# Softplus limit folded into VectorE's product, token statistics on ScalarE, gates one step later, the last softplus steps in halves

## Chip, cores and metric

One core of one Trainium2 chip. The metric is the device time of one execution in microseconds (us).

## What is computed

Sixteen sequences of 375 frames with 128 features pass a token layer, a two-directional state-space layer and a layer of 64 experts, of which four are used per token. The change lies in the state-space layer. Cut to what matters, with L = 371 tokens, 256 model channels, E = 512 inner channels (four chunks m of 128) and 16 states n:

```python
h = relu(windows(x) @ W + b) * scale + shift              # tokens
u = rmsnorm(layernorm(h))                                 # both need mean and variance of each token
xc, z = split(u @ inproj)
xc = silu(causal_conv(xc))                                # 4 taps
dt = softplus(xdbl[:, :64] @ dtw + dtb);  B, C = the rest of xdbl = xc @ xproj
h_n[t] = exp(dt[t] * A_n) * h_n[t-1] + dt[t] * xc[t] * B_n[t]      # for each of 16 states
y = sum over n of h_n * C_n, + xc * D;  y = y * silu(z);  out = rmsnorm(y @ outproj + residual)
```

Forward and backward (time reversed) directions are added. The softplus is written as max(x,0) + log(1+e), e = exp(-|x|), and log(1+e) in two ranges: above LOG_T = 1/32 by ScalarE's logarithm ("big"), below it by a cubic without constant term in min(e, LOG_T) ("small"): min(e, LOG_T) * (square(a * min(e, LOG_T) + b) + c).

## The kernel before

The program `tower` (lines 90 to 1053) runs 32 units one after the other: the forward and the backward direction of each sequence. Even units are forward, odd ones backward; a loop of 15 rounds holds an odd and the even unit behind it, with the first and the last unit outside. A unit has SS = 32 steps: 16 states for the first pair of chunks (p = 0, chunks 0 and 1), then 16 for the second (p = 1). The experts' program follows and is untouched.

In step s of a unit the engines do, each in its own written order and tied by semaphores:

- ACT (ScalarE), `decay` L623: exp(dt * A_n) of two chunks into PSUM, one step ahead, two buffers; `copy_b` L635: B of an even state to PSUM, two steps ahead.
- DVE (VectorE), `drive` L843 for even states and POOL (GpSimd), `drive` L968 for odd ones: dbx = dt*xc * B; four buffers.
- DVE, `scan` L855: the recurrence over the 742 positions of a chunk pair, into one of four hs buffers. It waits for the drive, the decay, and POOL's weighing four states earlier.
- POOL, `weigh` L978: pr = hs * C, one step later; four buffers, each released by PE.
- PE (TensorE), `add_state` L463: adds pr into the sum y_ps, two steps later. After 16 states DVE's `gate` L871 multiplies y_ps by silu(z), at step T_GATE of the next sixteen (steps 2 and 18). The first `add_state` of the next sixteen waits for it (`y2_done`).

SP (the sync engine's DMA queue) loads B and C in groups of two states as rows spread over 128 partitions (`load_group` L354), each once POOL's products and weighings have released the buffer. Here and there it stores a result or loads the next frames.

Beside this, each unit prepares the next one, at fixed steps (constants F_ for PE's products, T_ for the rest, lines 47 to 55; ACT takes a product one step after PE forms it). All PE products of this work pass through one PSUM tile, `misc`, so each waits for the one before to be taken. Steps 0 to 7: input products, ACT's `take_x`, three DVE convolution taps per chunk (`convolve` L804, at steps 1, 3, 5, 7). Step 8: the two SiLUs on ACT (`silu` L568) with a table load before and after. Steps 10 to 18: the unit before is finished (output product, squares, power, weighting, accumulation), and the projections of dt are made and taken. Then the softplus, on whole tiles of four chunks (1484 columns):

- ACT step 19 `softplus_exp` L597, 20 `softplus_big` L602, 21 `softplus_ln` L611, 23 `square_small` L616
- DVE step 21 `limit` L816, 22 `log1p_big` L826, 24 `log1p_small` L821, 25 `add_dt` L832, 26 `form_dtx` L838

Even units also make the tokens of the next sequence: DVE `take_tokens`, `shift_tokens`, `tokens` L789 at steps 21 to 24 (the last with three small operators, L800 to 802, on the variances and means), POOL `token_power` L988 at step 25, ACT `normalise` L672 (six operators) at step 26, PE's transposes at 28 and 29.

DVE's order within a step, on which the steps above can be followed:

```python
for step in range(SS if own else T_GATE + 1):
    if before and step == T_GATE:
        gate(after(u, -1), 1)
    if own and step == T_GATE + NS:
        gate(u, 0)
    at_u, s = at(u, step + 1)
    if s % 2 == 0 and (own if at_u == u else nxt):
        drive(at_u, s)
    if own:
        scan(u, step)
    if nxt:
        prepare(u, step)
```

ACT copies B, forms the decay of the next step and then does the step's preparing work; POOL weighs the state of the step before, then drives the one two steps on, then does its other work.

Of the kernel before, what the change touches and what calls it, by code (L numbers as in the profile page):

```python
# [25 lines left out]
NS = 16  # L26
# [5 lines left out]
MC = 2  # L32
# [15 lines left out]
F_TOK, F_Z, F_TT = [(19, 20), (22,)], [24, 25, 26, 27], [28, 29]  # L48

T_GATE, T_SILU, T_EVAC, T_POW, T_SCALE, T_WEIGHT, T_ACC, T_MOVE = 2, 8, [10, 13], 14, 15, 16, 17, 18  # L50

T_EXP, T_BIG, T_LN, T_LIMIT, T_SQUARE = 19, 20, 21, 21, 23
T_BIG_V, T_SMALL, T_ADD, T_DTX = 22, 24, 25, 26

T_TAKE, T_SHIFT, T_TOKV, T_TOKQ, T_NORM = [21, 23], [22, 24], 24, 25, 26
# [34 lines left out]
def tower(nc, t, h2_dram, x_dram, rows_dram):  # L90
# [7 lines left out]
    with ctx:  # L98
# [26 lines left out]
        eps_c = sb("eps_c", [128, 4])  # L125
# [68 lines left out]
        sp_min = sem("sp_min")  # L194
# [88 lines left out]
        def released(u, what):  # L283
# [15 lines left out]
            if kind == "tok":  # L299
                return tok_v, q * 13 + (2 + 2 * j)  # L300
# [239 lines left out]
        def _(act):  # L540
# [45 lines left out]
            def softplus_in(u, m):  # L586
# [3 lines left out]
                if m == 0:  # L590

                    if later(due := cnt(p, 1)):
                        act.wait_ge(dt_done, due)
# [8 lines left out]
            def softplus_big(u):  # L602

                p, d = after(u), (u[1] + 1) % 2
                act.wait_ge(sp_a, cnt(p, 4, 1))
# [5 lines left out]
            def softplus_ln(u):  # L611
                p, d = after(u), (u[1] + 1) % 2
                act.wait_ge(sp_a, cnt(p, 4, 2))
                nc.scalar.activation(dtx[d][:, :, :], dtx[d][:, :, :], ACT.Ln, bias=eps_c[:, 1:2]).then_inc(sp_a, 1)

            def square_small(u):  # L616

                p = after(u)
                act.wait_ge(sp_min, cnt(p, 1, 1))
                nc.scalar.activation(spq[:, :, :], spm[:, :, :], ACT.Square, scale=SQUARE[0],  # L620
                                     bias=eps_c[:, 3:4]).then_inc(sp_a, 1)

# [48 lines left out]

            def normalise(u, q):  # L672
# [18 lines left out]
            def prepare(u, step):  # L691
# [69 lines left out]
        def _(dve):  # L761
# [27 lines left out]
            def tokens(u, q):  # L789
                for j, (t0, n) in enumerate(TT):  # L790
                    dve.wait_ge(tok_v, q * 13 + (2 if j < 2 else 4))
                    nc.vector.bn_stats(bn[0:n, j, :], h_new[0:n, j, :]).then_inc(tok_v, 1)
                dve.wait_ge(tok_v, q * 13 + 7)
# [22 lines left out]
            def limit(u):  # L816

                dve.wait_ge(sp_a, cnt(after(u), 4, 2))
                nc.vector.tensor_scalar(spm[:, :, :], spm[:, :, :], LOG_T, None, ALU.min).then_inc(sp_min, 1)  # L819

            def log1p_small(u):  # L821
                p = after(u)
                dve.wait_ge(sp_a, cnt(p, 4, 4))
                nc.vector.scalar_tensor_tensor(spq[:, :, :], spq[:, :, :], SQUARE[2], spm[:, :, :], ALU.add, ALU.mult).then_inc(sp_v, 1)

            def log1p_big(u):  # L826
                p, d = after(u), (u[1] + 1) % 2
                dve.wait_ge(sp_a, cnt(p, 4, 3))
# [3 lines left out]
            def add_dt(u):  # L832
# [926 lines left out]
```

## Time and profile before

| | us |
|---|---|
| median of 3 runs | 3985.31 (3982.57 to 3985.57) |
| the profiled execution | 3982.04 |
| its span, first to last instruction | 3980.2 |
| first and last state scan of the tower | 149.2 to 3273.8 |

The profile is one execution. The tower's state loop fills the span from 150 to 3275 us; what lies behind belongs to the experts. DVE, ACT, POOL, PE and SP run side by side, so a busy share over the whole span says little: a unit has stretches in which different engines set the pace. The tables of waits name who was waited for; a timeline gives start and duration of each instruction (an `x2` is two of them in a row) and in brackets the idle time ahead of it with what ended it. Ends and starts of neighbours overlap by some 0.05 to 0.1 us. The stretch looked at is one round of the loop in the middle of the tower, an odd unit (1626.75 to 1721.49) and the even one behind it (to 1823.01).

### The profile page before, as it was taken

Reading aid. Unit: us, or ns where it says so; the run is one execution under the profiler, and the core shown is the slowest. Engines: PE = TensorE matmul, PEld = TensorE weight load, DVE = VectorE, ACT = ScalarE, POOL = GpSimd, SP = SyncE. Lnnn points to the kernel's source line nnn. Section 1 sums busy time; section 2 is a strip of 40 time slices with the busy share of each in tenths; the row PEclk is TensorE's granted clock in tenths of the full one; section 3 lists DMA queues with packets and bytes.
Section 4 is the critical chain, followed back from the end, with each engine's and each line's share of the span. In section 5 each row is a group of like instructions: output and inputs, shape, how many; then the busy total and the mean of one; then the engine's idle time right before and its main releaser. Section 6 shows DMA issues by size and latency. Waiting matters only on the chain. (4 is left out here: it accounts for less than half of the span.)

```text
span 3980.2 us, 51719 instructions
## 1 busy us (share of the span) xinstructions
PE 2949.4 (74%) x10332; PEld 1800.3 (45%) x10332; DVE 3328.6 (84%) x4225; ACT 2371.8 (60%) x4671; POOL 3281.4 (82%) x2057
## 2 busy tenths in 40 slices
PE   1687877778777787877877787777878772446986
PEld 1344444444444444444444444444444441335775
DVE  1599898999999999999999999989999975884566
ACT  0566666666666666666666666666666651114765
POOL 4489898989898989898999999999999993762476
PEclk9799999999999999899999999999899995557999
DMA  1243434343434343434343434343434337325898
GB/s 60 93 148 125 150 131 145 130 152 127 150 132 148 128 147 134 148 127 148 127 148 130 152 129 146 129 146 129 148 127 153 128 115 258 105 93 173 277 326 290
DMA packets 234154, 591.77 MB, mean 149 GB/s; under 512 B 21569, under 2 KB 147282, under 8 KB 233682
## 3 DMA queue, kind: packets, MB, share of 16 engines
q1 hardware_dynamic: 215890, 540.58, 39.1%
q0 software_dynamic: 18048, 49.31, 3.9%
q14 instruction: 202, 1.65, 0.1%
q8 instruction: 14, 0.23, 0.0%
HBM read 518.45 MB, written 104.77 MB: 157 GB/s over the span
## 5 line engine op out<-in xcount | busy, mean ns | idle before, releaser
L985 POOL TENSOR_TENSOR pr<-hs,grp 128x742 f32<-128x742 f32 x1024 | 1859.9, 1826 | 272.3 <-DVE hs L869 268.9
L869 DVE TENSOR_TENSOR_SCAN hs<-da,dbx 128x744 f32<-128x744 f32 x1024 | 1715.8, 1693 | 105.7 <-ACT da L631 56.1
L471 PE MATMUL y_ps<-pr,ident 128*128 128x371 f32 x4096 | 1517.5, 503 | 208.1 <-POOL pr L985 171.6
L631 ACT ACTIVATE da<-dt,neg_a 128x370 f32<-128x370 f32 x2048 | 1082.0, 561 | 748.3 <-DVE hs L869 737.1
L471 PEld LDWEIGHTS y_ps<-pr,ident 128*128 128x128 f32 x4096 | 794.0, 200 | 809.5 <-POOL pr L985 289.1
L975 POOL TENSOR_TENSOR dbx<-dtx,grp 128x742 f32<-128x742 f32 x512 | 858.9, 1678 | 56.5 <-DVE dtx L841 56.5
L442 PE MATMUL misc<-u_t,w_in 128*128 128x371 f32 x1024 | 446.5, 565 | 267.7 <-DVE xc L814 150.2
L852 DVE TENSOR_TENSOR dbx<-dtx,b_ps 128x742 f32<-128x742 f32 x512 | 463.5, 905 | 52.1 <-ACT b_ps L641 52.0
L442 PEld LDWEIGHTS misc<-u_t,w_in 128*128 128x128 f32 x1024 | 205.8, 216 | 485.3 <-DVE xc L814 210.9
L641 ACT ACTIVATE b_ps<-grp 128x371 f32<-128x371 f32 x512 | 241.1, 471 | 201.4 <-DVE dbx L852 126.8
L1699 POOL DMA_INDIRECT h_all<-y_dram,taken x188 | 187.3, 996 | 174.5 <-SPq L1315 105.2
L422 PE MATMUL misc<-tokw,x_t 128*128 128x256 f32 (+1 forms) x510 | 151.6, 455 | 158.8 <-DVE hr_new L787 89.9
L814 DVE SCALAR_TENSOR_TENSOR xc<-misc,vec,xc 128x368 f32<-128x368 f32 (+2 forms) x384 | 228.5, 595 | 37.8 <-ACT xc L556 28.8
L1687 POOL DMA_INDIRECT x_dram<-hn_all,pos x188 | 184.2, 980 | 83.5 <-issue 56.6
L422 PEld LDWEIGHTS misc<-tokw,x_t 128*128 128x128 f32 (+1 forms) x510 | 113.2, 226 | 197.9 <-DVE hr_new L787 99.8
L1410 PE MATMUL up_ps<-hn_t,h_all 128*128 128x128 f32 x1008 | 164.8, 286 | 33.4 <-ACT h_all L1485 24.9
L491 PE MATMUL misc<-w_out,y 128*128 128x256 f32 (+1 forms) x768 | 183.1, 381 | 0.0
L819 DVE TENSOR_SCALAR spm<-spm 128x1484 f32<-128x1484 f32 x32 | 157.4, 4917 | 19.9 <-ACT dtx L609 19.9
L876 DVE TENSOR_TENSOR y<-y_ps,sz 128x742 f32<-128x742 f32 x64 | 59.2, 926 | 119.7 <-PE y_ps L471 119.7
L1410 PEld LDWEIGHTS up_ps<-hn_t,h_all 128*128 128x128 f32 x1008 | 132.7, 192 | 56.5 <-DVE hn_t L1631 37.6
L491 PEld LDWEIGHTS misc<-w_out,y 128*128 128x128 f32 (+1 forms) x768 | 143.8, 187 | 23.1
L1418 PE MATMUL dn_ps<-h_all,at 128*128 128x256 f32 x504 | 151.5, 382 | 0.9 <-ACT at L1466 0.8
(147 smaller groups left out, 3464.6 us busy)
## 6 DMA issues: line engine op xcount, KB each, us to landing
grp<-rows_dram SPq DMA_DIRECT2D x512, 742.0 KB, 4.0
x_dram<-in_zeros SPq DMA_DIRECT2D x15, 2176.0 KB, 12.6
h_all<-x_dram SPq DMA_DIRECT2D x84, 384.0 KB, 5.4
y_dram<-h_all SPq DMA_DIRECT2D x84, 384.0 KB
w_all<-in_experts SPq DMA_DIRECT2D x8, 2048.0 KB, 20.8
h_all<-h_dram SPq DMA_DIRECT2D x46, 128.0 KB
out<-h_all SPq DMA_DIRECT2D x46, 128.0 KB, 4.7
h_all<-h_dram SPq DMA_DIRECT2D x3, 1536.0 KB, 7.3
```

The lines of the kernel that those rows point to most:

```text
L422: nc.tensor.matmul(out, x_t[:, t0 + c:t0 + c + n], tokw[:, c, :], start=(c == 0), stop=False)
L442: mm = nc.tensor.matmul(misc[:, 0:L], w_in[d][:, c, m * 128:(m + 1) * 128], u_t[:, c, :], start=(c == 0), stop=(c == 1))
L471: mm = nc.tensor.matmul(y_ps[:, m, 0:L], ident[:, :], pr[s % NP][:, m, 0:L], start=(n == 0), stop=(n == NS - 1))
L491: mm = nc.tensor.matmul(out, y2[:, m, t0:t0 + n], w_out[d][:, m, :], start=False, stop=(m == EC - 1))
L631: a = nc.scalar.activation(da[s % NA][:, m * LP + 1:m * LP + L], dt_[d][:, MC * p + m, 1 - d:L - d], ACT.Exp, scale=neg_a[d][:, MC * p + m ...
L641: nc.scalar.activation(b_ps[:, 0:L], grp[g % NG][:, 2, :], ACT.Copy).then_inc(b_copied, 1)
L814: nc.vector.scalar_tensor_tensor(x, misc[:, of[0]:of[1]], vec[d][:, m, k:k + 1], x, ALU.mult, ALU.add).then_inc(conv, 1)
L852: nc.vector.tensor_tensor(dbx[s % NX][:, :, d:d + L], dtx[d][:, MC * p:MC * p + MC, :], b_ps[:, None, 0:L].to_broadcast([128, MC, L]), ALU ...
L869: nc.vector.tensor_tensor_scan(o, a, b, 0.0, ALU.mult, ALU.add).then_inc(h_done, 1)
L975: nc.gpsimd.tensor_tensor(dbx[s % NX][:, :, d:d + L], dtx[d][:, MC * p:MC * p + MC, :], grp[g % NG][:, 3, None, :].to_broadcast([128, MC, ...
L985: nc.gpsimd.tensor_tensor(pr[s % NP][:, :, 0:L], hs[s % NH][:, :, d:d + L], grp[g % NG][:, s % 2, None, :].to_broadcast([128, MC, L]), ALU ...
L1410: mm = nc.tensor.matmul(up_ps[p][:, 0:128], wx[k % DEEP][:, c * HX:(c + 1) * HX], xs_t[k % DEEP][:, c, :], start=(c == 0), stop=(c == 1))
```

## The change

The minimum of e and LOG_T is no longer an operator on the whole tile (`limit`). ACT forms the rest, relu(LOG_T - e), at step 22, its square at 23 and adds the cubic's constant (`slope_small`) at 24, and DVE's product takes the minimum as its first operator, at step 25 in place of 24. `add_dt` and `form_dtx` do one chunk pair each: the first at steps 26 and 27 of the unit before, the second at steps 8 and 9 of the unit's own; the drives and decays of state 0 and of state 16 each wait for their half (`dt_done` and `dtx_done` count two per unit). The three small token operators go from DVE (step 24) to ACT (`token_stats`, step 25); POOL's power and ACT's normalisation come one step later (26, 27), PE's transposes at 29 and 30. The gates move from steps 2 and 18 to 3 and 19. The semaphores' counts follow; of the diff, counts, constants and set-up that say no more are cut.

```diff
-F_TOK, F_Z, F_TT = [(19, 20), (22,)], [24, 25, 26, 27], [28, 29]
-T_GATE, T_SILU, T_EVAC, T_POW, T_SCALE, T_WEIGHT, T_ACC, T_MOVE = 2, 8, [10, 13], 14, 15, 16, 17, 18
-T_EXP, T_BIG, T_LN, T_LIMIT, T_SQUARE = 19, 20, 21, 21, 23
-T_BIG_V, T_SMALL, T_ADD, T_DTX = 22, 24, 25, 26
-T_TAKE, T_SHIFT, T_TOKV, T_TOKQ, T_NORM = [21, 23], [22, 24], 24, 25, 26
+F_TOK, F_Z, F_TT = [(19, 20), (22,)], [24, 25, 26, 27], [29, 30]
+T_GATE, T_SILU, T_EVAC, T_POW, T_SCALE, T_WEIGHT, T_ACC, T_MOVE = 3, 8, [10, 13], 14, 15, 16, 17, 18
+T_EXP, T_BIG, T_LN, T_REST, T_SQUARE, T_SLOPE = 19, 20, 21, 22, 23, 24
+T_BIG_V, T_SMALL, T_ADD, T_DTX = 22, 25, [26, 8], [27, 9]
+T_TAKE, T_SHIFT, T_TOKV, T_STAT, T_TOKQ, T_NORM = [21, 23], [22, 24], 24, 25, 26, 27
...
             def softplus_ln(u):
                 p, d = after(u), (u[1] + 1) % 2
-                act.wait_ge(sp_a, cnt(p, 4, 2))
+                act.wait_ge(sp_a, cnt(p, 6, 2))
                 nc.scalar.activation(dtx[d][:, :, :], dtx[d][:, :, :], ACT.Ln, bias=eps_c[:, 1:2]).then_inc(sp_a, 1)
+            def rest_of_limit(u):
+                nc.scalar.activation(spq[:, :, :], spm[:, :, :], ACT.Relu, scale=-1.0, bias=eps_c[:, 4:5]).then_inc(sp_a, 1)
             def square_small(u):
-                p = after(u)
-                act.wait_ge(sp_min, cnt(p, 1, 1))
-                nc.scalar.activation(spq[:, :, :], spm[:, :, :], ACT.Square, scale=SQUARE[0],
+                act.wait_ge(sp_a, cnt(after(u), 6, 4))
+                nc.scalar.activation(spq[:, :, :], spq[:, :, :], ACT.Square, scale=-SQUARE[0],
                                      bias=eps_c[:, 3:4]).then_inc(sp_a, 1)
+            def slope_small(u):
+                act.wait_ge(sp_a, cnt(after(u), 6, 5))
+                nc.scalar.activation(spq[:, :, :], spq[:, :, :], ACT.Identity, bias=eps_c[:, 5:6]).then_inc(sp_a, 1)
...
-                if s == 0:
-                    act.wait_ge(dt_done, cnt(u, 1, 1))
+                if n == 0:
+                    act.wait_ge(dt_done, cnt(u, 2, p + 1))
...
+            def token_stats(u, q):
+                act.wait_ge(tok_v, q * 10 + 10)
+                if later(due := q * 2):
+                    act.wait_ge(tok_q, due)
+                nc.scalar.activation(norm_x[:, 0, :], mv[:, :, 1], ACT.Identity, bias=eps_c[:, 0:1])
+                nc.scalar.activation(norm_x[:, 1, :], mv[:, :, 1], ACT.Identity, scale=1.0 + EPS, bias=eps_c[:, 6:7])
+                nc.scalar.activation(minus_mean[:, :], mv[:, :, 0], ACT.Copy, scale=-1.0).then_inc(stat_a, 1)
...
                 for j, (t0, n) in enumerate(TT):
                     nc.vector.bn_aggr(mv[0:n, j, :], bn[0:n, j, :]).then_inc(tok_v, 1)
-                dve.wait_ge(tok_v, q * 13 + 10)
-                nc.vector.tensor_scalar(norm_x[:, 0, :], mv[:, :, 1], 1.0, EPS, ALU.mult, ALU.add).then_inc(tok_v, 1)
-                nc.vector.tensor_scalar(norm_x[:, 1, :], mv[:, :, 1], 1.0 + EPS, EPS * EPS, ALU.mult, ALU.add).then_inc(tok_v, 1)
-                nc.vector.tensor_scalar(minus_mean[:, :], mv[:, :, 0], -1.0, None, ALU.mult).then_inc(tok_v, 1)
...
-            def limit(u):
-                dve.wait_ge(sp_a, cnt(after(u), 4, 2))
-                nc.vector.tensor_scalar(spm[:, :, :], spm[:, :, :], LOG_T, None, ALU.min).then_inc(sp_min, 1)
             def log1p_small(u):
-                p = after(u)
-                dve.wait_ge(sp_a, cnt(p, 4, 4))
-                nc.vector.scalar_tensor_tensor(spq[:, :, :], spq[:, :, :], SQUARE[2], spm[:, :, :], ALU.add, ALU.mult).then_inc(sp_v, 1)
+                dve.wait_ge(sp_a, cnt(after(u), 6, 6))
+                nc.vector.scalar_tensor_tensor(spq[:, :, :], spm[:, :, :], LOG_T, spq[:, :, :], ALU.min, ALU.mult).then_inc(sp_v, 1)
             def log1p_big(u):
                 p, d = after(u), (u[1] + 1) % 2
-                dve.wait_ge(sp_a, cnt(p, 4, 3))
+                dve.wait_ge(sp_a, cnt(p, 6, 3))
                 nc.vector.scalar_tensor_tensor(dt_[d][:, :, :], dtx[d][:, :, :], log_t[:, 0:1], dt_[d][:, :, :],
                                                ALU.subtract, ALU.add).then_inc(sp_v, 1)
...
-            def add_dt(u):
-                p, d = after(u), (u[1] + 1) % 2
-                dve.wait_ge(sp_v, cnt(p, 2, 2))
-                nc.vector.tensor_tensor(dt_[d][:, :, :], dt_[d][:, :, :], spq[:, :, :], ALU.add).then_inc(dt_done, 1)
-            def form_dtx(u):
-                p, d = after(u), (u[1] + 1) % 2
-                dve.wait_ge(dt_done, cnt(p, 1, 1))
-                nc.vector.tensor_tensor(dtx[d][:, :, :], dt_[d][:, :, :], xc[d][:, :, :], ALU.mult).then_inc(dtx_done, 1)
+            def add_dt(u, half_):
+                d, c = u[1] % 2, slice(MC * half_, MC * half_ + MC)
+                dve.wait_ge(sp_v, cnt(u, 2, 2))
+                nc.vector.tensor_tensor(dt_[d][:, c, :], dt_[d][:, c, :], spq[:, c, :], ALU.add).then_inc(dt_done, 1)
+            def form_dtx(u, half_):
+                d, c = u[1] % 2, slice(MC * half_, MC * half_ + MC)
+                dve.wait_ge(dt_done, cnt(u, 2, half_ + 1))
+                nc.vector.tensor_tensor(dtx[d][:, c, :], dt_[d][:, c, :], xc[d][:, c, :], ALU.mult).then_inc(dtx_done, 1)
...
-                if s == 0:
-                    dve.wait_ge(dtx_done, cnt(u, 1, 1))
+                if s % NS == 0:
+                    dve.wait_ge(dtx_done, cnt(u, 2, p + 1))
...
                 for step in range(SS if own else T_GATE + 1):
@@ -911,6 +924,10 @@
                         drive(at_u, s)
                     if own:
                         scan(u, step)
+                    if own and step == T_ADD[1]:
+                        add_dt(u, 1)
+                    if own and step == T_DTX[1]:
+                        form_dtx(u, 1)
                     if nxt:
                         prepare(u, step)
...
-                if s == 1:
-                    pool.wait_ge(dtx_done, cnt(u, 1, 1))
+                if s % NS == 1:
+                    pool.wait_ge(dtx_done, cnt(u, 2, p + 1))
...
             def token_power(q):
-                pool.wait_ge(tok_v, q * 13 + 13)
+                pool.wait_ge(stat_a, q + 1)
```

## Rows read from the trace of the kernel before

**Rows 1.** The page: busy us, share of the span, instructions by engine.

```profile
PE 2949.4 (74%) x10332; PEld 1800.3 (45%) x10332; DVE 3328.6 (84%) x4225; ACT 2371.8 (60%) x4671; POOL 3281.4 (82%) x2057
```

**Rows 2.** Windows of an odd and an even unit: busy us by engine, added up.

```profile
sum 196.26, PE 155.49 PEld 89.54 DVE 178.54 ACT 130.16 POOL 179.07; mean PE 77.75 PEld 44.77 DVE 89.27 ACT 65.08 POOL 89.53
```

**Rows 3.** POOL's waits in the four half units, in order of time.

```profile
POOL pr L985 <- DVE hs L869: 5.3, 5, 1.2
...
POOL pr L985 <- DVE hs L869: 2.8, 2, 2.5
...
POOL pr L985 <- DVE hs L869: 4.0, 5, 1.0
...
POOL pr L985 <- DVE hs L869: 4.6, 4, 2.5
POOL scales L994 <- DVE minus_mean L802: 0.3, 1, 0.3
```

**Rows 4.** DVE's limit and small operator by line: ns min/median/max, whole execution.

```profile
L819 DVE TENSOR_SCALAR spm<-spm x32: 932/4990/5253, 134.1 to 3155.2; 128x1484 f32<-128x1484 f32 x32
...
L800 DVE TENSOR_SCALAR norm_x<-mv x17: 168/1767/1779, 84.1 to 3171.7; 128x3 f32<-128x3 f32 x17
```

**Rows 5.** DVE's timeline, steps 18 to 27, odd, one row even: start, duration, idle.

```profile
1674.74 0.93 DVE L876 TENSOR_TENSOR y<-y_ps,sz 128x742 f32<-128x742 f32 x1 [3.73 <-PE y_ps L471]
...
1683.67 4.89 DVE L819 TENSOR_SCALAR spm<-spm 128x1484 f32<-128x1484 f32 x1
...
1690.10 1.73 DVE L829 SCALAR_TENSOR_TENSOR dt<-dtx,log_t,dt 128x1484 f32<-128x1484 f32 x1
...
1707.07 3.29 DVE L869 TENSOR_TENSOR_SCAN hs<-da,dbx 128x744 f32<-128x744 f32 x2
...
1787.00 2.89 DVE L829 SCALAR_TENSOR_TENSOR dt<-dtx,log_t,dt 128x1484 f32<-128x1484 f32 x1
```

**Rows 6.** POOL's timeline across the limit.

```profile
1684.55 1.76 POOL L975 TENSOR_TENSOR dbx<-dtx,grp 128x742 f32<-128x742 f32 x1
1686.26 1.51 POOL L985 TENSOR_TENSOR pr<-hs,grp 128x742 f32<-128x742 f32 x1
1690.25 3.20 POOL L985 TENSOR_TENSOR pr<-hs,grp 128x742 f32<-128x742 f32 x1 [2.48 <-DVE hs L869]
```

**Rows 7.** DVE's operators with two SBUF inputs by line: ns min/median/max.

```profile
L824 DVE SCALAR_TENSOR_TENSOR spq<-spq,spm x32: 1687/1696/2404, 137.4 to 3173.5; 128x1484 f32<-128x1484 f32 x32
...
L841 DVE TENSOR_TENSOR dtx<-dt,xc x32: 1669/1672/1703, 140.9 to 3180.8; 128x1484 f32<-128x1484 f32 x32
```

**Rows 8.** ACT's groups in this pair of units: busy us, mean ns, idle.

```profile
L631 ACT ACTIVATE da<-dt,neg_a 128x370 f32<-128x370 f32 x128 | 67.7, 561 | 47.2 <-DVE hs L869 46.4
...
L620 ACT ACTIVATE spq<-spm,eps_c 128x1484 f32<-128x1484 f32 x2 | 3.0, 1516 | 0.0
...
L677 ACT ACTIVATE hr_new<-hr_new,shifts,scales 128x256 f32<-128x256 f32 (+1 forms) x3 | 1.6, 588 | 0.0
...
L689 ACT ACTIVATE ss<-ss,eps_c 128x3 f32<-128x3 f32 x2 | 0.6, 296 | 0.1
```

**Rows 9.** POOL's timeline at the power, even unit.

```profile
1798.16 2.63 POOL L994 TENSOR_TENSOR scales<-norm_x,half 128x6 f32<-128x6 f32 x1 [0.33 <-DVE minus_mean L802]
```

**Rows 10.** PE's timeline ahead of the gate of step 18.

```profile
1672.48 0.89 PE L460 MATMUL misc<-xp,w_r 128*128 128x371 f32 x2
1673.21 1.41 PE L471 MATMUL y_ps<-pr,ident 128*128 128x371 f32 x4
```

**Rows 11.** POOL's weighing by line: one of its waits, whole execution.

```profile
  PE y_ps L471: 2.1, 4
```

**Rows 12.** Timeline of ACT and DVE at the two SiLUs, steps 8 to 10.

```profile
1646.24 1.28 ACT L572 ACT_TABLE_LOAD   x1
...
1650.33 1.28 ACT L576 ACT_TABLE_LOAD   x1
...
1652.72 1.71 DVE L869 TENSOR_TENSOR_SCAN hs<-da,dbx 128x744 f32<-128x744 f32 x1 [1.77 <-ACT da L631]
```

More of the change, by code:

```diff
@@ L124, in tower @@
         skip = [sb(f"skip{d}", [128, EC, 128]) for d in range(2)]
-        eps_c = sb("eps_c", [128, 4])
+        eps_c = sb("eps_c", [128, 7])
         log_t = sb("log_t", [128, 1])
@@ L193, in tower @@
         sp_v = sem("sp_v")
-        sp_min = sem("sp_min")
+        stat_a = sem("stat_a")
         sync_go = sem("sync_go")
@@ L299, in released @@
             if kind == "tok":
-                return tok_v, q * 13 + (2 + 2 * j)
+                return tok_v, q * 10 + (2 + 2 * j)
             return uT_done, q * 2 + (j + 1)
@@ L590, in softplus_in @@
                 if m == 0:
-                    if later(due := cnt(p, 1)):
+                    if later(due := cnt(p, 2)):
                         act.wait_ge(dt_done, due)
@@ L604, in softplus_big @@
                 p, d = after(u), (u[1] + 1) % 2
-                act.wait_ge(sp_a, cnt(p, 4, 1))
+                act.wait_ge(sp_a, cnt(p, 6, 1))
                 if later(due := cnt(u, SS)):
@@ L706, in prepare @@
                     softplus_ln(u)
+                if step == T_REST:
+                    rest_of_limit(u)
                 if step == T_SQUARE:
                     square_small(u)
+                if step == T_SLOPE:
+                    slope_small(u)
+                if u[1] % 2 == 0 and step == T_STAT:
+                    token_stats(u, batch(u, 1, 1))
                 if u[1] % 2 == 0 and step == T_NORM:
@@ L742, in _ @@
                 nc.scalar.activation(neg_a[d][:, :, :], vec[d][:, :, TAPS + 3:NV], ACT.Exp).then_inc(setup_a, 1)
+            token_stats(PROLOGUE, 0)
             normalise(PROLOGUE, 0)
@@ L779, in shift_tokens @@
             def shift_tokens(u, q, j):
-                dve.wait_ge(tok_v, q * 13 + (1 + 2 * j))
+                dve.wait_ge(tok_v, q * 10 + (1 + 2 * j))
                 if j == 0:
@@ L790, in tokens @@
                 for j, (t0, n) in enumerate(TT):
[L791 removed]
+                    dve.wait_ge(tok_v, q * 10 + (2 if j < 2 else 4))
                     nc.vector.bn_stats(bn[0:n, j, :], h_new[0:n, j, :]).then_inc(tok_v, 1)
[L793 removed]
+                dve.wait_ge(tok_v, q * 10 + 7)
                 dve.sem_inc(stats_go, 1)
@@ L891, in prepare @@
                         tokens(u, q)
-                if step == T_LIMIT:
-                    limit(u)
                 if step == T_BIG_V:
@@ L897, in prepare @@
                     log1p_small(u)
-                if step == T_ADD:
-                    add_dt(u)
-                if step == T_DTX:
-                    form_dtx(u)
+                if step == T_ADD[0]:
+                    add_dt(after(u), 0)
+                if step == T_DTX[0]:
+                    form_dtx(after(u), 0)
             def unit(u, before=True, own=True, nxt=True):
@@ L929, in _ @@
             nc.vector.memset(eps_c[:, 2:3], -LOG_T)
-            nc.vector.memset(eps_c[:, 3:4], SQUARE[1])
+            nc.vector.memset(eps_c[:, 3:4], SQUARE[0] * LOG_T + SQUARE[1])
+            nc.vector.memset(eps_c[:, 4:5], LOG_T)
+            nc.vector.memset(eps_c[:, 5:6], SQUARE[2])
+            nc.vector.memset(eps_c[:, 6:7], EPS * EPS)
             nc.vector.memset(eps_c[:, 1:2], 1.0 + LOG_T).then_inc(setup_v, 1)
```

## The prediction, made before the changed kernel had run

> I call VectorE DVE, ScalarE ACT, TensorE PE and GpSimd POOL, and number a unit's steps 0 to 31.
>
> **What bounds the kernel now.** I read the page's busy times first [rows 1]: over the whole span DVE and POOL are nearly level, so the stage must be looked at by itself. The busy times of one odd and one even unit together, at half span [rows 2], show the level inside the tower: of 196.26 us for the pair DVE works 178.54 and POOL 179.07, ACT only 130.16. Neither is the bound all the time. POOL's waits, taken in the two halves of each unit [rows 3], say where it loses time: always to DVE's scan, 5.3 and 4.0 us beside the convolutions (steps 1 to 10), 2.8 and 4.6 (and 0.3 before the power) beside the softplus (steps 21 to 27). In between POOL runs without a gap and DVE waits for it. So the unit is a chain that swaps sides, tied by rings of four buffers: what DVE saves counts only where POOL has run dry, and what POOL is spared counts elsewhere.
>
> Why POOL runs dry at the softplus is seen in the limit. It takes 0.93 us where POOL does nothing yet and 4.99 in the median [rows 4]. In DVE's timeline [rows 5] it starts at 1683.67 and ends at 1688.56; in POOL's [rows 6] a product and a weighing go through meanwhile, the last ends at 1687.77, and 0.8 us later the limit is done. It waits until POOL has nothing left, and POOL then idles 2.48 us for the next scan. The small normalisation operator shows the same wait: 0.17 alone, 1.77 in the loop [rows 4]. A DVE operator with two SBUF inputs behaves otherwise: it waits for the running POOL instruction (2.89 us instead of 1.73) [rows 5] and holds up POOL's next, 3.20 instead of 1.51 [rows 6].
>
> The Trainium skill (SBUF — State Buffer, Who interferes with whom) says that a two-port VectorE operator and a GpSimd one exclude each other for one whole instruction, in order of issue. By that the limit would wait for one POOL instruction, and be worth, as an estimate, 1.76 + 0.93 = 2.7 us to DVE. The trace has 4.99, with more than one passing, and I go by the trace. The same section says that an operator with two SBUF inputs contends too; here the trace agrees (3.20 against 1.51), and it speaks against splitting such operators.
>
> **The change, part by part**, against the profiled execution (3982.04 us; the median is 3.3 above it, and I give the result on the median).
>
> 1. The limit goes. Its min moves into the product, which stays one operator with two SBUF inputs; its present form takes 1.70 in the median and 2.40 at most [rows 7]. I cost the min at nothing, with bounds of 0 and 0.7. DVE's side from the gate of step 18 to scan 27 was 32.3 us in the odd unit (1674.74 to 1707.07) [rows 5], and is about 24.2 without the limit (4.8 from start to start), the halves (2 x 0.85) and scan 18, which goes ahead (1.6), or 26 with waits for POOL; POOL's nine steps take 9 x 2.5 and up to four stalls of 1.5, 28. So POOL no longer runs dry there. What comes back is its idle time: 2.8 us per odd, 4.6 per even unit [rows 3].
>
> 2. ACT takes a rest and a slope, each like the square, 1.52 us [rows 8]. One such operator per step in steps 19 to 24, with the decay's two of 0.56 and 0.2 for half a copy of B, makes up to 2.8 us per step, 2.6 where their ends overlap. POOL needs 1.72 + 1.72 + 1.5 to 1.72 for two steps, 2.5 to 2.6 each, and its stalls by DVE on top. Ahead of its decays ACT stood idle for 47.2 us in this pair, nearly all for scans [rows 8], and that hides the two; if the cover fails ACT paces these steps (rival a). Ahead of the first unit nothing hides them: 3.0 us more there, less the halves left out, 1.7: about one us, once.
>
> 3. Statistics by ACT: DVE is rid of 1.77 + 0.3 us per even unit, ACT gets three of 0.3 [rows 8], in its idle time. The 0.3 us that POOL waited for them go [rows 3]. The powers start one step later and POOL reaches them with work in hand, so ACT stands at the normalisation (six operators, 3.0 us [rows 8]) until POOL's 2.63 are over [rows 9], some 5 us, and scans 29 and 30 are late. Behind the power POOL has three weighings and two products in hand, 8.7 us; normalise, copy, decay and scan need 3.0 + 1.4 + 1.7 = 6.1. So this costs nothing, with 2.6 us to spare; each us beyond them would cost 16. The transposes move one step, and the last is taken at step 31, ahead of the first input product that PE makes behind older state sums anyway. SP issues nothing earlier or later in its queue; its group loads wait for POOL's weighings, as now.
>
> 4. Gates one step later. The gate at step 18 waited 3.73 us for PE, where the 16th sum stands behind the last projection of dt (1672.48, then 1673.21) [rows 10]. One scan now goes ahead of it, 1.6 us less wait on DVE. POOL is busy then, so this counts only as cover for part 1. PE's next sum waits for the gate; POOL waits for PE 2.1 us in all now [rows 11], and its ring leaves 2.7 to 4.5 us. Nothing.
>
> 5. Halves. Half of add and dtx moves to steps 8 and 9 of the own unit, where DVE stands 1.77 us for the decay behind the two SiLUs and their table loads [rows 12]. Two halves of 0.85 (1.67 whole [rows 7]) fit there; if they did not, DVE's 1.7 us would cost 53 in 31 units. POOL is held up 1.5 us by them, at a place where it would have waited 1.0 to 1.2 for scan 10. So 1.5 us of stall leaves POOL's busy stretch and about 0.5 is added here: 1.0 gained per unit. Two more instructions per unit, 0.1 us on DVE, are hidden.
>
> 6. What comes with it. Without the drain POOL enters the convolutions with more work in hand: 0.3 us behind the loop's branch, 0.9 in the other unit, mean 0.6. Against that: in even units the small product fell beside the power, and now holds up a weighing (1.45, of which 0.75 returns where a half falls beside the power): 0.7. And with POOL always running each two-input operator of DVE may wait up to 1.76 for it; six per unit instead of four, mostly under the backlog, 0.4 per unit taken, bounds 0 and 1.8.
>
> The sum, with 16 even and 15 odd units that prepare another: 16 x (4.6 + 0.3) + 15 x 2.8 = 120; halves 31; backlog 19; small product -11; two-input waits -12. Together 147 us, and 3985 - 147 = **3838**. By the first rule cited from the Trainium skill, DVE would get back 2.3 us less per limit, and the sum would be some 71 less, an estimate.
>
> **Rivals.** (a) ACT paces steps 19 to 24, or its late decays do: the backlog does not build and POOL still waits between the softplus operators. Then only the 2.48 us return: 31 x 2.48 - 23 = 54, 3931. For it: up to 2.8 against POOL's 2.6; against: POOL's stalls make its steps 2.8 to 3.2. 14%. (b) Only one POOL instruction and its own time, 1.76 + 0.93 of the 4.99, are the limit's doing; the other 2.3 would be lost to some later wait of DVE. Then 31 x 2.3 = 71 of the sum stay away: 76, 3909. Against it: POOL idles 2.48 us right behind the limit [rows 6]. 8%. It is the case that the rule of the Trainium skill above would make. (c) The gates cost more: PE's sums of the next sixteen start a step later, and POOL's ring of four fills. If POOL stands for one scan, drive and copy per gate, 3.3 us, 63 gates cost 208, and 3985 - 147 + 208 = 4046. It decides as soon as POOL's wait passes 147 / 63 = 2.3 us per gate. Against it: 2.1 us of such waits now, and a scan between gate and need. 5%. (d) POOL is the bound through and through and its wait only moves to the lag limit: 3980, no change. Against: 17 us of idle time per pair [rows 3]. 5%. (e) The larger backlog also covers half of the waits at the convolutions, 3 us per unit: 3838 - 45 to 93, about 3770. 9%.
>
> **How the numbers follow.** The forecast, 3800 to 3875, has 59%. From 3785 to 3932 the forecast, (a), (b) and part of (e) are inside, and 2 in 10 out. A change below 0.2% (8 us) cannot be told from none. Faster: forecast, a, b, e, 0.90; same 0.05; slower 0.05.
>
> **What would show it.** Right: POOL's waits for scans between steps 11 and 31 gone, its idle time at the convolutions 2 to 4 us per unit and none before weighing 10; no DVE operator over 3 us; the add and dtx halves of steps 8 and 9 ahead of a shorter wait for the decay; DVE idle more than now, POOL's share near 97% of a unit. Wrong: waits of POOL for scans at steps 22 to 30 (a), for PE's sums behind the gates (c), or DVE's wait for the decay grown at step 29 until POOL idles too.

## The result, and the profile after

The changed kernel takes **3953.03 us** (median of 4 runs, 3948.11 to 3955.63), the kernel before 3983.94 beside it (4 runs, 3980.67 to 3985.57). The ratio is 0.9922, 95% interval 0.9905 to 0.9939. So it is 31 us faster, 0.8%: clear of the spread between runs, but a fifth of the 147 that were forecast, and 3953 lies above the range of 3785 to 3932.

The page's busy line [as rows 1]; the profiled execution has a span of 3952.1 us:

```profile
PE 2909.6 (74%) x10332; PEld 1788.2 (45%) x10332; DVE 3351.9 (85%) x4209; ACT 2471.8 (63%) x4786; POOL 3235.2 (82%) x2057
```

POOL works 46 us less than before, DVE 23 us more, with 16 instructions fewer. Windows of an odd and the even unit behind it, busy us of each engine, and their sum [as rows 2]:

```profile
1611.25:1707.31 96.06, 74.74 (x216) 42.25 (x214) 89.86 (x71) 65.48 (x120) 85.62 (x52) 0.93 0.44 151
1707.31:1805.54 98.23, 78.37 (x256) 46.63 (x256) 90.03 (x78) 70.63 (x131) 90.02 (x54) 0.97 0.37 130
sum 194.29, PE 153.12 PEld 88.88 DVE 179.90 ACT 136.11 POOL 175.64; mean PE 76.56 PEld 44.44 DVE 89.95 ACT 68.06 POOL 87.82
```

The pair takes 194.29 us instead of 196.26; 15.5 pairs of 1.97 make up the 31 us. But POOL was busy 179.07 of them and now 175.64: its work shrank by 3.4 us and its idle time **grew** by 1.5, from 17.2 to 18.7. POOL's waits in the four half units say where (us, times, longest) [as rows 3]:

```profile
POOL pr L1005 <- DVE hs L884: 4.5, 4, 1.9
...
POOL pr L1005 <- DVE hs L884: 4.8, 3, 4.1
POOL rms L1042 <- ACT ss L707: 1.1, 1, 1.1
...
POOL pr L1005 <- DVE hs L884: 3.0, 3, 1.3
...
POOL pr L1005 <- DVE hs L884: 5.0, 3, 4.1
```

At the convolutions the waits fell, from 5.3 and 4.0 to 4.5 and 3.0. At the softplus, where they were to go, they rose in the odd unit from 2.8 to 4.8, and are 5.0 in the even one, where they were 4.6 and 0.3 for the token statistics. One wait of 4.1 us makes most of each. A wait of 1.1 us for the squares (`rms`) is new in this unit; over the whole execution that wait is 24.0 us in place of 15.4.

Min, median and max in ns of DVE's two softplus products and the halves of add [as rows 4 and 7]:

```profile
L843 DVE SCALAR_TENSOR_TENSOR dt<-dtx,log_t,dt x32: 1764/7282/7956, 135.6 to 3126.3; 128x1484 f32<-128x1484 f32 x32
...
L838 DVE SCALAR_TENSOR_TENSOR spq<-spm,spq x32: 1678/1694/2767, 140.2 to 3142.1; 128x1484 f32<-128x1484 f32 x32
...
L850 DVE TENSOR_TENSOR dt<-dt,spq x64: 899/906/6812, 141.9 to 3179.2; 128x742 f32<-128x742 f32 x64
```

The big operator took 1.73 us in odd units and 2.89 in even ones before [rows 5], and takes 7.28 in the median now. The small one and the halves are at their own 1.69 and 0.91 in the median. The big one in DVE's timeline, odd unit: start us, duration, idle before [as rows 5]:

```profile
1660.95 0.93 DVE L891 TENSOR_TENSOR y<-y_ps,sz 128x742 f32<-128x742 f32 x1 [1.83 <-PE y_ps L471]
...
1670.86 7.94 DVE L843 SCALAR_TENSOR_TENSOR dt<-dtx,log_t,dt 128x1484 f32<-128x1484 f32 x1
1678.72 0.91 DVE L867 TENSOR_TENSOR dbx<-dtx,b_ps 128x742 f32<-128x742 f32 x1
...
1685.21 2.75 DVE L838 SCALAR_TENSOR_TENSOR spq<-spm,spq 128x1484 f32<-128x1484 f32 x1
```

And POOL's across it [as rows 6]:

```profile
1670.59 1.76 POOL L995 TENSOR_TENSOR dbx<-dtx,grp 128x742 f32<-128x742 f32 x1
1672.30 3.23 POOL L1005 TENSOR_TENSOR pr<-hs,grp 128x742 f32<-128x742 f32 x2
1675.47 1.77 POOL L995 TENSOR_TENSOR dbx<-dtx,grp 128x742 f32<-128x742 f32 x1
1681.33 3.35 POOL L1005 TENSOR_TENSOR pr<-hs,grp 128x742 f32<-128x742 f32 x2 [4.09 <-DVE hs L884]
```

Lay one on the other. Big starts at 1670.86, while POOL's product of 1670.59 runs. Two weighings and one more product follow (1672.30 to 1677.24). Then big gets its turn: 1.6 us later, about its own time, it is done (1678.80). POOL stands 4.09 us for the scan queued behind big. It is the picture of the limit in [rows 5] and [rows 6], with four POOL instructions in place of three, and a longer operator.

What did go as forecast: the halves at steps 8 and 9, in DVE's timeline,

```profile
1728.36 0.90 DVE L850 TENSOR_TENSOR dt<-dt,spq 128x742 f32<-128x742 f32 x1
...
1731.63 1.50 DVE L856 TENSOR_TENSOR dtx<-dt,xc 128x742 f32<-128x742 f32 x1
1733.05 1.69 DVE L884 TENSOR_TENSOR_SCAN hs<-da,dbx 128x744 f32<-128x744 f32 x1
```

stand where DVE waited 1.77 us for the decay [rows 12]; the scan at 1733.05 no longer waits, and over the whole execution DVE's scans wait 6.2 us for decays in place of 56.1. POOL's weighings of the same stretch

```profile
1728.52 2.37 POOL L1005 TENSOR_TENSOR pr<-hs,grp 128x742 f32<-128x742 f32 x1 [0.88 <-DVE hs L884]
1730.85 1.50 POOL L995 TENSOR_TENSOR dbx<-dtx,grp 128x742 f32<-128x742 f32 x1
1732.30 4.29 POOL L1005 TENSOR_TENSOR pr<-hs,grp 128x742 f32<-128x742 f32 x2
```

are held up (2.37, and 4.29 for two), and none waits ahead of the one for scan 10. The gate of step 18 waits 1.83 us for PE instead of 3.73 [rows 5, 10]. ACT, which was to have room, has it; its idle time ahead of its decays, by the page:

```profile
L639 ACT ACTIVATE da<-dt,neg_a 128x370 f32<-128x370 f32 x2048 | 1081.2, 561 | 479.6 <-DVE hs L884 449.4
```

is nearly all for scans. It does not pace these steps.

### The profile page after: what moved, and what is told of

Its sections match the earlier page's. It is cut to its first block and busy times, and to the rows that moved or that the text cites. A ratio compares the mean times of both kernels' runs of the same rounds, so it can differ in the third digit from the quotient of the medians.

```text
span 3952.1 us, 52031 instructions
## 1 busy us (share of the span) xinstructions
PE 2909.6 (74%) x10332; PEld 1788.2 (45%) x10332; DVE 3351.9 (85%) x4209; ACT 2471.8 (63%) x4786; POOL 3235.2 (82%) x2057
## 5 line engine op out<-in xcount | busy, mean ns | idle before, releaser
L1005 POOL TENSOR_TENSOR pr<-hs,grp 128x742 f32<-128x742 f32 x1024 | 1835.1, 1804 | 285.5 <-DVE hs L884 282.7
L995 POOL TENSOR_TENSOR dbx<-dtx,grp 128x742 f32<-128x742 f32 x512 | 849.3, 1659 | 57.9 <-DVE dtx L856 57.9
L442 PE MATMUL misc<-u_t,w_in 128*128 128x371 f32 x1024 | 431.6, 549 | 336.5 <-DVE xc L833 121.8
L843 DVE SCALAR_TENSOR_TENSOR dt<-dtx,log_t,dt 128x1484 f32<-128x1484 f32 x32 | 236.3, 7384 | 21.5 <-ACT dtx L614 21.5
L491 PE MATMUL misc<-w_out,y 128*128 128x256 f32 (+1 forms) x768 | 196.1, 401 | 0.0
L422 PE MATMUL misc<-tokw,x_t 128*128 128x256 f32 (+1 forms) x510 | 122.4, 388 | 81.0 <-DVEq L970 68.5
L460 PE MATMUL misc<-xp,w_r 128*128 128x371 f32 x256 | 108.9, 507 | 55.5 <-ACT spm L595 54.9
L422 PEld LDWEIGHTS misc<-tokw,x_t 128*128 128x128 f32 (+1 forms) x510 | 94.9, 189 | 111.5 <-DVEq L970 68.5
```

The source lines that it names most:

```text
L442: mm = nc.tensor.matmul(misc[:, 0:L], w_in[d][:, c, m * 128:(m + 1) * 128], u_t[:, c, :], start=(c == 0), stop=(c == 1))
L491: mm = nc.tensor.matmul(out, y2[:, m, t0:t0 + n], w_out[d][:, m, :], start=False, stop=(m == EC - 1))
L843: nc.vector.scalar_tensor_tensor(dt_[d][:, :, :], dtx[d][:, :, :], log_t[:, 0:1], dt_[d][:, :, :], ALU.subtract, ALU.add).then_inc(sp_v, 1)
L995: nc.gpsimd.tensor_tensor(dbx[s % NX][:, :, d:d + L], dtx[d][:, MC * p:MC * p + MC, :], grp[g % NG][:, 3, None, :].to_broadcast([128, MC, ...
L1005: nc.gpsimd.tensor_tensor(pr[s % NP][:, :, 0:L], hs[s % NH][:, :, d:d + L], grp[g % NG][:, s % 2, None, :].to_broadcast([128, MC, L]), ALU ...
```

## The experiments

An operator of DVE and one of POOL are said here to share a port if one of them waits while the other runs; of DVE's these are above all the softplus operators. The theory tested from here on is called **first in line** (the expectations call it the drain theory): whichever of them comes first once POOL has work in hand waits until POOL has run out of it. The operators behind it find POOL waiting, and look cheap. Removing the limit handed its wait to big. The rival is that form counts, as the prediction read [rows 5]. Gains and losses of runs below are taken from the ratio to the kernel before, measured beside each run.

**One part of the change at a time.** `limit_alone` is the kernel before with min(e, LOG_T) in the small product and ACT's rest and slope:

```diff
-T_EXP, T_BIG, T_LN, T_LIMIT, T_SQUARE = 19, 20, 21, 21, 23
-T_BIG_V, T_SMALL, T_ADD, T_DTX = 22, 24, 25, 26
+T_EXP, T_BIG, T_LN, T_REST, T_SQUARE, T_SLOPE = 19, 20, 21, 22, 23, 24
+T_BIG_V, T_SMALL, T_ADD, T_DTX = 22, 25, 26, 27
```

> The kernel before with the limit part alone (rest, square and slope on ACT at steps 22 to 24, the min in DVE's product at step 25, add and dtx whole at steps 26 and 27; gates at steps 2 and 18 and the token statistics on DVE as before). Drain theory (the first DVE operator on the port shared with POOL waits until POOL has nothing ready, whatever its kind): the wait of the limit passes to the operator of step 22, which takes 5 us or more in place of 2.3; time within 15 us of before. The theory of the prediction (two-input operators wait for one POOL instruction only): no DVE operator over 3 us, faster by 80 to 120 us. Third theory (the limit part gains, the gates take it back): as the second.

4003.23 us, ratio 1.0053 (1.0039 to 1.0068): slower, by 21, a little more than the 15 that the drain theory allowed. Its big operator, ns min/median/max:

```profile
L834 DVE SCALAR_TENSOR_TENSOR dt<-dtx,log_t,dt x32: 1762/7294/7529, 135.5 to 3178.5; 128x1484 f32<-128x1484 f32 x32
```

So the change of owner needs nothing of the other three parts. `gates_alone`:

```diff
-T_GATE, T_SILU, ... = 2, 8,
+T_GATE, T_SILU, ... = 3, 8,
```

> The kernel before with the gates at steps 3 and 19 alone. Drain theory: DVE is one scan further ahead at step 21, so POOL's backlog is larger and the limit takes 6 to 7 us in place of 5.0; the gate's wait of 3.7 falls to about 2; time 0 to 20 us faster. Third theory: the later gates cost 80 us or more, seen as waits of POOL for PE.

3988.06 us, ratio 1.0022 (1.0013 to 1.0031), 9 us slower. The limit now takes

```profile
L819 DVE TENSOR_SCALAR spm<-spm x32: 933/5250/5345, 132.9 to 3158.3; 128x1484 f32<-128x1484 f32 x32
```

5.25 in the median, where 4.99 was [rows 4]; 6 to 7 us and a gain were expected. The even units' 5.24 are as before, and the odd ones' rise from 4.9 to 5.3, where one scan more stands ahead of the limit. Whether this is what costs the 9 us is not shown: the execution in the profile is the fastest of twelve, 3979.28 us, and lost nothing. `stats_alone`:

```diff
-T_TAKE, T_SHIFT, T_TOKV, T_TOKQ, T_NORM = [21, 23], [22, 24], 24, 25, 26
+T_TAKE, T_SHIFT, T_TOKV, T_STAT, T_TOKQ, T_NORM = [21, 23], [22, 24], 24, 25, 26, 27
```

> The kernel before with the token statistics on ACT alone (power and normalisation one step later, transposes at 29 and 30). All theories: the 1.77 us operator leaves DVE in even units; faster by at most 16 x 2.1 = 34 us, by nothing if POOL is the slower side there: 5 to 30 us faster.

3986.01 us, ratio 1.0015 (1.0006 to 1.0023): 6 us slower, below the 0.2% that the prediction counts as no change, and not the gain that was expected. `halves_alone`:

```diff
-T_BIG_V, T_SMALL, T_ADD, T_DTX = 22, 24, 25, 26
+T_BIG_V, T_SMALL, T_ADD, T_DTX = 22, 24, [25, 8], [26, 9]
```

> The kernel before with add and dtx in halves alone (steps 25 and 26 of the unit before, 8 and 9 of the own). All theories: DVE gets 1.7 us back per unit in steps 25 and 26 and the halves of steps 8 and 9 lie in the wait for the decay behind the SiLUs: 20 to 45 us faster; POOL's idle time before weighing 10 falls from 1.0 to 1.2 to about 0.1.

3947.28 us, ratio 0.9919 (0.9906 to 0.9932), 32 us faster: as much as the whole change brings. But it is not brought in the same units. From the first scan of a unit to that of the next, the mean of units 1 to 30 is, in us:

| | even units | odd units |
|---|---|---|
| before | 102.2 | 94.4 |
| `limit_alone` | 100.6 | 97.3 |
| `halves_alone` | 101.9 | 92.2 |
| `undo_limit` (below) | 100.4 | 94.2 |
| the whole change | 98.9 | 95.4 |

The halves alone gain in odd units, the whole change in even ones. In `halves_alone` the limit drained POOL in only five of the fifteen odd units, which take 92.9 us each; in the other ten it took 1.15 us, and nine of them take 91.6 to 92.0. One of either kind in DVE's timeline:

```profile
1668.32 1.16 DVE L819 TENSOR_SCALAR spm<-spm 128x1484 f32<-128x1484 f32 x1
...
1859.74 4.92 DVE L819 TENSOR_SCALAR spm<-spm 128x1484 f32<-128x1484 f32 x1
```

So some 9 x 1.2 = 11 us of the gain, an estimate, come from limits that happened not to drain POOL.

**The rest, with the limit's part undone** (`undo_limit`: gates, statistics and halves on the kernel before, the limit at step 21 as it was).

> The changed kernel with the limit part undone (limit on DVE at step 21, square at 23, small at 24, halves at 25, 26 and 8, 9; gates at 3 and 19 and statistics on ACT as changed). If the three other parts add up as measured alone, (9 + 6 - 33 = -18) 3962; then the limit part is worth 9 us inside the change though it cost 21 alone. Drain theory: the limit takes about 5.2 us and POOL waits 2.5 us behind it. If the limit part is what the change loses by, 3930 or less.

3953.3 us, ratio 0.9937 (0.9924 to 0.9951); the whole change has 0.9922 (0.9905 to 0.9939). Inside the change its main part is worth nothing that can be measured, as two effects cancel: by the table it takes 1.5 us off the even units and adds 1.2 to the odd ones. In `undo_limit` the limit takes 5.25 us in the median, and POOL waits 2.48 us behind it in every unit. The parts do not add up: the four alone sum to 21 + 9 + 6 - 32, no gain at all.

**What the wait belongs to.** `no_big` leaves big out of the changed kernel, so the high range of the logarithm is missing from dt:

```diff
-                nc.vector.scalar_tensor_tensor(dt_[d][:, :, :], dtx[d][:, :, :], log_t[:, 0:1], dt_[d][:, :, :],
-                                               ALU.subtract, ALU.add).then_inc(sp_v, 1)
+                dve.sem_inc(sp_v, 1)
```

> The changed kernel without DVE's operator of step 22 (dt misses the high range of the softplus). Drain theory: the next operator on the shared port, the small product of step 25, takes the wait and lasts 4 us or more in place of 1.7 to 2.8; the time falls by at most 31 x 1.6 to 2.5 us, 3875 to 3910. Rival theory (the operator of step 22 is slow by itself, by its operands or by ACT's rest running beside it): no DVE operator over 3 us, POOL's wait at weighing 23 gone, 3953 - 31 x 7 = 3740 to 3840.

3851.29 us, ratio 0.9680 (0.9664 to 0.9696), below the one expectation (3875 to 3910) and above the other (3740 to 3840), so neither has the size. The small product, ns:

```profile
L838 DVE SCALAR_TENSOR_TENSOR spq<-spm,spq x32: 1704/4778/6116, 139.8 to 3033.7; 128x1484 f32<-128x1484 f32 x32
```

takes 4.78 instead of 1.69. It is the next in line, and the wait passed to it, for two or three POOL instructions instead of four.

`limit_two_inputs` asks the question of form directly. It is the kernel before, and only the limit reads SBUF twice:

```diff
-nc.vector.tensor_scalar(spm[:, :, :], spm[:, :, :], LOG_T, None, ALU.min)
+nc.vector.scalar_tensor_tensor(spm[:, :, :], spm[:, :, :], LOG_T, spm[:, :, :], ALU.min, ALU.min)
```

> The kernel before, whole, with its limit given a second SBUF input at the same place: min(min(x, LOG_T), x) instead of min(x, LOG_T), the same values. Only the form of the one operator changes; by itself it should take about 1.7 us instead of 0.93. If place and backlog decide (theory): it waits as the limit did, 4.06 us in the median, so it takes 5.7 to 5.8 us (4.99 before) and POOL still idles 2.5 to 3.3 us behind it; 3985 to 4010 us, ratio 1.000 to 1.007. If the form decides, as the prediction read it (a two-input operator waits for the running POOL instruction alone): 1.7 to 3.4 us, POOL's idle time behind it gone, and the time falls by some 60 to 100 us, to 3880 to 3925.

4002.86 us, ratio 1.0051 (1.0035 to 1.0068). By line, then DVE's timeline, then POOL's, of this run:

```profile
L819 DVE SCALAR_TENSOR_TENSOR spm<-spm x32: 1705/5738/6028, 134.0 to 3177.0; 128x1484 f32<-128x1484 f32 x32
...
1694.22 5.69 DVE L819 SCALAR_TENSOR_TENSOR spm<-spm 128x1484 f32<-128x1484 f32 x1
...
1701.44 1.73 DVE L829 SCALAR_TENSOR_TENSOR dt<-dtx,log_t,dt 128x1484 f32<-128x1484 f32 x1
...
1695.09 1.80 POOL L975 TENSOR_TENSOR dbx<-dtx,grp 128x742 f32<-128x742 f32 x1
1696.80 1.54 POOL L985 TENSOR_TENSOR pr<-hs,grp 128x742 f32<-128x742 f32 x1
1701.60 3.20 POOL L985 TENSOR_TENSOR pr<-hs,grp 128x742 f32<-128x742 f32 x1 [3.25 <-DVE hs L869]
```

With two inputs it waits as with one: 5.74 us in the median, the product and the weighing pass, and POOL idles 3.25 us. Big, one scan on, takes its 1.73: it comes just behind the drain. By form the limit should have taken 1.7 to 3.4 us and the kernel 3880 to 3925: that reading falls, and first in line holds here.

**The port's whole price.** `port_free` replaces all two-input softplus operators of the changed kernel by sums over one input, so dt and dt*xc are not formed (one of four edits shown):

```diff
-nc.vector.tensor_tensor(dt_[d][:, c, :], dt_[d][:, c, :], spq[:, c, :], ALU.add)
+nc.vector.tensor_reduce(junk[:, ...], dt_[d][:, c, :], axis=AX.X, op=ALU.add)
```

> The changed kernel with DVE's six operators with two SBUF inputs (big, small, two halves of add and of dtx) put out of the way of the port: each is a sum over as many elements of one SBUF tile (about 1.6 and 0.85 us of DVE time as before); dt and dt*x are not formed. Drain theory: no DVE operator over 2 us, POOL neither held up (no weighing over 1.8 us) nor dry between steps 11 and 31; per unit 4.1 + 0.7 us of idle time and 5.5 us of stalls return: 3953 - 31 x 9 to 10 = 3640 to 3680. If the port only stalls POOL by the operators' own time and the long operator had another cause, 3953 - 31 x 5.5 = 3780.

3720.45 us, ratio 0.9351 (0.9335 to 0.9366), between the two expectations. By its page,

```profile
PE 2855.5 (77%) x10332; PEld 1756.4 (47%) x10332; DVE 3107.2 (84%) x4209; ACT 2462.7 (66%) x4786; POOL 3103.3 (83%) x2057
```

POOL works 132 us less and DVE 245 us less than in the changed kernel, with as many instructions. From first scan to first scan even units take 91.0 us and odd ones 88.4, in place of 98.9 and 95.4, and behind the first unit POOL's weighings of states 11 to 31 never wait for a scan. The sums take the operators' own time (1.67 to 1.70 us on whole tiles, 0.90 on halves). So sharing the port costs the changed kernel 3953 - 3720 = 233 us by the medians, 227 by the ratios, over 7 per unit. What the prediction wanted back was there to be had, but not by taking one of the users away.

**Less backlog in front of big.** `big_at_23` puts it one step later:

```diff
-T_BIG_V, T_SMALL, T_ADD, T_DTX = 22, 25, [26, 8], [27, 9]
+T_BIG_V, T_SMALL, T_ADD, T_DTX = 23, 25, [26, 8], [27, 9]
```

> The changed kernel with DVE's big one step later, at 23, an odd step, behind whose scan no drive of POOL and DVE follows at once. Drain theory (every ready POOL instruction goes first): three POOL instructions pass instead of four, the operator takes 6.0 to 6.6 us instead of 7.3 to 7.9, POOL then waits 3.3 instead of 4.1 us: 31 x 0.8 = 25, 3915 to 3935. If the wait were a fixed turn of arbitration, no change.

3912.17 us, ratio 0.9832 (0.9818 to 0.9845), 36 us below the change by the ratios. Big, ns:

```profile
L843 DVE SCALAR_TENSOR_TENSOR dt<-dtx,log_t,dt x32: 1765/5470/6132, 135.8 to 3086.7; 128x1484 f32<-128x1484 f32 x32
```

Three POOL instructions pass instead of four, and POOL's wait behind it is 3.26 us instead of 4.09. `four_in_a_row` drains once for all (`T_BIG_V, T_SMALL, T_ADD, T_DTX = 25, 25, [25, 8], [25, 9]`).

> The changed kernel with big, small and the first halves of add and dtx one behind the other at step 25, no wait added. Drain theory: the first takes 6 to 7 us, the other three run in the drained port (1.7, 0.9, 0.9) and hold up no POOL instruction; POOL waits once, about 1.7 + 1.7 + 0.9 + 0.9 + 0.8 + 1.6 - 0.1 = 7.5 us, against 4.1 + 0.9 of waits and 2 to 3 of stalls now: 3945 to 3965, no gain to speak of.

3932.06 us, ratio 0.9885 (0.9869 to 0.9900), better than the 3945 to 3965 that were expected. Big takes

```profile
L843 DVE SCALAR_TENSOR_TENSOR dt<-dtx,log_t,dt x32: 1765/4775/6119, 135.6 to 3115.6; 128x1484 f32<-128x1484 f32 x32
```

in the median (6 to 7 were expected), and the three behind it 1.69, 0.93 and 0.93. The price is in one place: POOL then waits 6.81 us in odd and 3.56 in even units.

**POOL told to stop.** `handover` makes POOL wait for each of the four operators of the changed kernel:

```diff
+if nxt and own and step == 22:
+    pool.wait_ge(sp_v, cnt(after(u), 2, 1))
+if nxt and own and step == 24:
+    pool.wait_ge(sp_v, cnt(after(u), 2, 2))
+if nxt and own and step == 25:
+    pool.wait_ge(dt_done, cnt(after(u), 2, 1))
+if nxt and own and step == 26:
+    pool.wait_ge(dtx_done, cnt(after(u), 2, 1))
```

> The changed kernel, whole, with four waits more on POOL: ahead of weighing 21 for big, of weighing 23 for small, of 24 for the half of add, of 25 for the half of dtx. POOL so leaves the port at a chosen instruction and each operator gets it after at most one or two. Drain theory: big falls from 7.3 us to 1.7 to 3.5, POOL's wait for the scan at weighing 23 (4.1) goes, and the time comes near the sum of the prediction, 3830 to 3880. Rival (POOL is late for these places, so the waits cost nothing and change nothing): 3953 and big still over 6 us. Other rival (POOL comes too early and stands): slower than 3953.

4038.96 us, ratio 1.0160 (1.0139 to 1.0181): slower than the changed kernel, as the second rival had it. Big by line, then POOL's waits:

```profile
L843 DVE SCALAR_TENSOR_TENSOR dt<-dtx,log_t,dt x32: 1752/2133/3059, 135.2 to 3202.8; 128x1484 f32<-128x1484 f32 x32
...
POOL pr L1005 <- DVE spq L838: 135.8, 31, 5.0
...
POOL pr L1005 <- DVE dtx L856: 90.8, 31, 2.9
...
POOL pr L1005 <- DVE dt L843: 55.6, 31, 2.2
...
POOL pr L1005 <- DVE dt L850: 31.1, 31, 1.0
```

Big falls to 2.13 us, so the drain is gone, but POOL pays (135.8 + 90.8 + 55.6 + 31.1) / 31 = 10.1 us per unit: three of the four stops stand two weighings ahead of the scan behind which DVE has the operator (weighing 23 waits for the small product, which follows scan 25), so DVE has two scans to do while POOL stands. `one_stop` keeps one, with the four in a row behind scan 25 and the stop ahead of that scan's own weighing:

```diff
+T_BIG_V, T_SMALL, T_ADD, T_DTX = 25, 25, [25, 8], [25, 9]
...
+if nxt and own and step == 26:
+    pool.wait_ge(dtx_done, cnt(after(u), 2, 1))
```

> As the kernel with the four in a row, and POOL stops once, ahead of weighing 25, until the four are done. Drain theory: the first waits only for what POOL has ahead of its stop, 3 to 4 us altogether 5; POOL stands 4.9 us less what it is late, and picks up a scan that is ready: 2.2 to 2.7 us per unit less than the changed kernel loses in steps 21 to 27: 3953 - 75 = 3860 to 3895. Rival (a stop costs POOL what the drain cost, as in the run with four stops): 3950 or more.

**3904.54 us**, ratio 0.9811 (0.9798 to 0.9825), a little above the 3860 to 3895 that were expected, and below both kernels. It is 29 us below `four_in_a_row`; from `big_at_23` it cannot be told, as the intervals overlap. DVE's timeline, then POOL's:

```profile
1657.74 4.64 DVE L843 SCALAR_TENSOR_TENSOR dt<-dtx,log_t,dt 128x1484 f32<-128x1484 f32 x1
1662.31 1.69 DVE L838 SCALAR_TENSOR_TENSOR spq<-spm,spq 128x1484 f32<-128x1484 f32 x1
1664.03 0.93 DVE L850 TENSOR_TENSOR dt<-dt,spq 128x742 f32<-128x742 f32 x1
1665.00 0.93 DVE L856 TENSOR_TENSOR dtx<-dt,xc 128x742 f32<-128x742 f32 x1
...
1659.05 1.77 POOL L995 TENSOR_TENSOR dbx<-dtx,grp 128x742 f32<-128x742 f32 x1
1666.15 3.24 POOL L1005 TENSOR_TENSOR pr<-hs,grp 128x742 f32<-128x742 f32 x2 [5.33 <-DVE dtx L856]
```

The four run in 8.2 us, big for 4.64 of them, as POOL still has a weighing and a product to finish (in even units, with the product alone, big takes 3.1); POOL stands 5.33 us once, and waits for no later scan of the unit.

## Why the prediction missed

1. **The step that failed** is in its first part: "A DVE operator with two SBUF inputs behaves otherwise: it waits for the running POOL instruction". The row behind it, big's 2.89 us [rows 5], was taken one scan behind the limit, when that had just emptied POOL. It showed what such an operator costs on a drained POOL, not what it costs when it comes first. `limit_two_inputs` shows that: the same place, two inputs, 5.74 us.
2. So **the first term** (120 us: POOL no longer runs dry at steps 21 to 27) did not come: with the limit's part undone the kernel takes the same 3953. POOL still runs dry, 4.09 us at a time where it was 2.48. Of the sign that would show it right, "no DVE operator over 3 us", big's 7.28 is the refutation. The limit had been the cheaper first in line: 0.93 us of its own against big's 1.7, and three POOL instructions against four.
3. **Rival (b)** was the nearest: the wait lost again at a later operator of DVE. It gave only 2.3 us to that operator and left the POOL idle time as gained, 3909; in the run the whole wait passed on and grew. The Trainium skill (SBUF — State Buffer, Who interferes with whom) says that order of issue and not the operator's shape decides who blocks. On shape the trace agrees (5.74 us with two inputs, 4.99 with one); a wait for one instruction by order of issue, as the prediction took it, it does not bear out: in the timelines above three POOL instructions start after big has started, and all pass it.
4. **The halves** (31 us) come to 32 alone, but the number is in part luck. The prediction had 1.0 us for every unit; the table above has 0.3 for even and 2.2 for odd ones. POOL's waits ahead of weighing 10 did fall as described, from 0.97 and 1.24 us (even, odd) to 0.08 and 0.33, but the halves hold up weighings 8 and 9 at the same place, 2.2 to 2.5 us each. In ten odd units a limit that no longer drained POOL added about what the even units lack.
5. **Gates and statistics** were costed at nothing: 9 and 6 us slower alone, at or below the size that counts as a change. Where they lose it was not settled.
6. **Backlog** (19 us) has nothing to rest on, as POOL still drains at every softplus. The 12 us for two-input waits were the term that should have been the large one: big's 32 calls take 236.3 us of DVE time by the page, 181 more than 32 x 1.73. Not all of that is lost by the kernel, but `port_free` puts the price of all six operators at some 230 us.
7. Rivals (a) and (c) are out: ACT idles 449 us for scans ahead of its decays, and POOL does not wait for PE at the gates. So is (d): POOL is not busy through and through, its idle time grew to 18.7 us per pair. Of (e) little came: the waits at the convolutions fell by 0.8 and 1.0 us, not by half.

The limit's part costs 21 us alone and nothing beside the other parts. By the table it gains alike in even units (1.6 us alone, 1.5 beside the others) and costs 2.9 in odd ones alone, 1.2 beside the others; why is open. Alone, the whole dt*xc waits too (2.52 us instead of 1.67), but the sum ahead of it waits less (1.67 in the mean instead of 2.07).

## What to carry to other kernels

An operator that always finds the other engine drained tells nothing of what it costs when it comes first: before moving or removing the one ahead of it, look at what state that one leaves. In this kernel the backlog that the first user of the port met counted, and not whether it read one input or two. Three remedies were measured against the changed kernel: gathering the users into one stretch (15 us less by the ratios), putting the first where the backlog is shorter (36), and gathering them with one stop of the other engine right where they run (44, not to be told from 36). Stops steps ahead made it slower. A large first term that rests on a single row should be bounded by the case that the wait has only changed owner, with the whole of it moved, its new owner's own time included.

## What had not been expected of the hardware

A DVE operator that shares the port with POOL may be passed not by one but by three or four POOL instructions in a row, as long as POOL has them ready (7.28 us for an operator of 1.73). Operators that read one SBUF input and reduce it neither waited nor held POOL up (`port_free`: 1.67 to 1.70 us for 1484 columns in all units). A semaphore wait on POOL of 5.33 us was cheaper than being left to drain (`one_stop` against `four_in_a_row`). Who gets the port is not explained, and first in line is not the whole rule. In ten odd units of `halves_alone` the limit got it after the one POOL instruction that ran (1.15 us). POOL was then 0.95 us behind, from the end of a scan to the start of its weighing; wherever the first operator drained POOL in units 1 to 30 of any run, it was 1.3 us or more. But the lag alone does not decide either: in the same ten units the small product and the first sum met POOL 2.98 and 3.63 us behind and still waited only for the running instruction (2.38 and 1.49 us, where 1.69 and 0.90 are their own). From unit 1 to unit 30, in no run was an operator behind the first passed by more than that. What decides for the first is open.
